# A conditioned transformer block on one core: the first norms of batches 1 to 3 spread over three engines, and another order and other buffers at the passage to the MLP

## What was changed

The first norms of batches 1 to 3: GpSimd also works out minus mean times inverse deviation (`shift`), ScalarE does the scaling of `aff` and all of `hat0` as one activation per tile, GpSimd multiplies by gamma and adds to the residual; VectorE keeps the moments. ScalarE and VectorE get these at new places in their lists, and for `n` of 7 and 11 GpSimd does the low halves of the probabilities after the normalising.

The passage: the first pieces of the MLP weights are loaded into `w1_first`, over the dead weights of the heads, and `w2_first`, over the dead Q and K, instead of `raw`; batch 2's input is loaded earlier; the transposes `X` of batches 1 to 3 (here and in the first pass for the MLP) stand in pairs between other products; the `res` and `hat1` of batches 1 to 3 get other places; GpSimd's order there is new; and the high halves of the MLP's hidden tiles move from VectorE to ScalarE.

```diff
 def pe_order():
...
-    steps += hh(0, 0, 2) + d(NH - 3) + hh(0, 2, 4) + d(NH - 2) + x(1, 1) + z(0, 0, 2) + d(NH - 1) + z(0, 2, 4)
-    steps += hh(1) + [("Y", G - 1, B - 1, i) for i in range(TT)] + x(1, 2)
-    steps += z(1, 0, 2) + hh(2) + z(1, 2, 4) + x(1, 3) + z(2) + hh(3)
+    y3 = [("Y", G - 1, B - 1, i) for i in range(TT)]
+    steps += hh(0, 0, 2) + d(NH - 3) + hh(0, 2, 4) + x(1, 1, 0, 2) + d(NH - 2) + x(1, 1, 2, 4)
+    steps += z(0, 0, 2) + d(NH - 1) + z(0, 2, 4) + hh(1)
+    steps += y3[:2] + x(1, 2, 0, 2) + y3[2:3] + x(1, 2, 2, 4) + y3[3:]
+    steps += z(1, 0, 2) + hh(2) + z(1, 2, 3) + x(1, 3, 0, 2) + z(1, 3, 4) + x(1, 3, 2, 4) + z(2) + hh(3)
...
-def put_stage0(b, sums, affs, hats):
+def put_norm(b, sums, scaled, moments, hats):
+
     for _i in range(TT):
         put(DVE_EXTRA, sums[_i], ("sum", b, _i))
-        put(DVE_EXTRA, affs[_i], ("aff", b, _i), ("mom", b, _i))
-        put(DVE_EXTRA, hats[_i], ("hat0", b, _i))
-
-
-put_stage0(1, [("V", 0, 0, 1)] * 4, [("V", 0, 0, 2)] * 2 + [("V", 0, 0, 3)] * 2, [("S", 2, 3)] * 4)
+        put(ACT_EXTRA, scaled, ("scaled", b, _i))
+        put(DVE_EXTRA, moments[_i], ("mom", b, _i))
+        put(ACT_EXTRA, hats, ("hat0", b, _i))
+
+
+put_norm(1, [("V", 0, 0, 1)] * 4, ("S", 0, 3), [("S", 1, 3)] * 2 + [("Q", 2)] * 2, ("S", 2, 3))
 for _b in (2, 3):
     _n = HG * _b
-    _y, _v = clump_tiles(_n - 1)
-    put_stage0(_b, [("O", _n - 8)] * 2 + [("O", _n - 7)] * 2, [("O", _n - 6), ("O", _n - 5)] + [("S", _n - 1, 3)] * 2,
-               [_v[1]] * TT)
-RES_AT = [clump_tiles(NH - 9)[0], clump_tiles(NH - 5)[0], [("Z", 0, i) for i in range(TT)],
-          [("Y", G - 1, B - 1, i) for i in range(TT)]]
-HAT1_AT = [[("O", NH - 10)] * 2 + [("O", NH - 9)] * 2, [("V", G - 1, B - 1, i) for i in range(TT)],
-           [("H", 1, i) for i in range(TT)], [("H", 2, i) for i in range(TT)]]
+    _v = clump_tiles(_n - 1)[1]
+    put_norm(_b, [("O", _n - 8)] * 2 + [("O", _n - 7)] * 2, ("O", _n - 6), [("S", _n - 1, 3)] * 2 + [_v[0]] * 2, _v[1])
+RES_AT = [clump_tiles(NH - 9)[0], clump_tiles(NH - 5)[0], clump_tiles(NH - 1)[1],
+          [("Y", G - 1, B - 1, TT - 1)] * 2 + [("Z", 1, 0), ("Z", 1, 1)]]
+HAT1_AT = [[("O", NH - 10)] * 2 + [("O", NH - 9)] * 2, clump_tiles(NH - 1)[0],
+           [("Z", 0, i) for i in range(TT)], [("H", 2, i) for i in range(TT)]]
...
+                if n == NH - 1:
+                    sp.wait_ge(m_done, AT[("K", n)] + 1)
+                    sp.dma_start(w1_first[:, :, :], w1_v[0]).then_inc(mlp_loaded[0], 16)
                     sp.wait_ge(xx_stored, 32)
-                    load_raw(w1_v[0], R_MLP)
-                if n == NH - 1:
-                    load_raw(w2_v[0], R_MLP + 1)
+                    load_x_back(2)
+                    sp.wait_ge(s_done, TT * NH)
+                    sp.dma_start(w2_first[:, :, :], w2_v[0]).then_inc(mlp_loaded[1], 16)
...
+            def inverse_std_and_shift(call):
+
+                inverse_std(call)
+                shifts[0] += 1
+                nc.gpsimd.tensor_scalar(shift[:, :], mean_var[:, :, 0], -1.0, 1.0, ALU.mult, ALU.mult).then_inc(mean_neg, 1)
+                pool.wait_ge(mean_neg, shifts[0])
+                pool.wait_ge(rstd_ready, call + 1)
+                nc.gpsimd.tensor_tensor(shift[:, :], shift[:, :], rstd[:, :], ALU.mult).then_inc(shift_ready, 1)
+
+            def gamma_and_x(b):
+
+                for i in range(TT):
+                    pool.wait_ge(z_scaled, TT * (b - 1) + i + 1)
+                    nc.gpsimd.tensor_tensor(raw[:, i, :], raw[:, i, :], wide[:, 0, :], ALU.mult).then_inc(z_gamma, 1)
+                for i in range(TT):
+                    at = TT * b + i
+                    pool.wait_ge(z_gamma, TT * (b - 1) + i + 1)
+                    pool.wait_ge(xb_done, at + 1)
+                    nc.gpsimd.tensor_tensor(acc[:, at, :], acc[:, at, :], raw[:, i, :], ALU.add).then_inc(x_added, 1)
...
                 if n == 0:
-                    inverse_std(2)
+                    inverse_std_and_shift(2)
...
+                if n == 0:
+                    gamma_and_x(1)
                 if n == 1:
-                    inverse_std(3)
+                    inverse_std_and_shift(3)
...
-                if n in (7, 11):
-                    inverse_std(2 * (b + 1) + 1)
+                if n in (6, 10):
+                    gamma_and_x(b + 1)
...
+            add_xx(2, range(2))
+
+            def w2_pieces(*pieces):
+                split_pieces(MO, FFN_AT[0][1], R_MLP + 1, pieces, src=w2_first)
+
+            used("V", G - 1, B - 1, TT - 1)
+            w2_pieces(0, 1)
+            for j in range(TT):
+                low_part(NH - 3, j)
+            w2_pieces(2)
+            for j in range(TT):
+                low_part(NH - 2, j)
+            inverse_std(2 * B + 2)
+            add_xx(2, range(2, TT))
+            w2_pieces(3)
+            for j in range(TT):
+                low_part(NH - 1, j)
+            add_xx(3, range(TT - 1))
+            inverse_std(2 * B + 3)
+            add_xx(3, range(TT - 1, TT))
...
+                elif kind == "scaled":
+                    b, i = n, tile[2]
+                    if i == 0:
+                        act.wait_ge(shift_ready, 2 * b - 1)
+                    nc.scalar.activation(raw[:, i, :], raw[:, i, :], ACT.Identity, bias=shift[:, i:i + 1],
+                                         scale=rstd[:, i:i + 1]).then_inc(z_scaled, 1)
+                elif kind == "hat0":
+                    b, i = n, tile[2]
+                    if i == 0:
+                        act.wait_ge(shift_ready, 2 * b)
+                    nc.scalar.activation(raw[:, i, :], acc[:, TT * b + i, :], ACT.Identity, bias=shift[:, i:i + 1],
+                                         scale=rstd[:, i:i + 1]).then_inc(hat_done, 1)
...
+                    act.wait_ge(gelu_done, at + 1)
+                    nc.scalar.copy(hid(n)[:, HI, j, :], x4[:, j, :]).then_inc(h_hi, 1)
...
                 elif kind == "H":
                     j = tile[2]
                     at = 4 * n + j
-                    dve.wait_ge(gelu_done, at + 1)
-                    v.tensor_copy(hid(n)[:, HI, j, :], x4[:, j, :]).then_inc(h_hi, 1)
                     dve.wait_ge(h_hi, at + 1)
```

More of the change, by code:

```diff
@@ L140 @@
     put(DVE_EXTRA, ("S", _n, 3), ("inv", _n, 1), ("inv", _n, 2))
-    put(DVE_EXTRA, _next[0], ("inv", _n, 3), ("turn", _n, 0))
-    put(DVE_EXTRA, clump_tiles(_n)[1][2] if _n in (7, 11) else _next[1],
-        ("turn", _n, 1), ("turn", _n, 2), ("turn", _n, 3))
-def put_stage0(b, sums, affs, hats):
+    _late = ("V", 0, 0, 3) if _n == 1 else clump_tiles(_n)[1][2] if _n in (7, 11) else _next[1]
+    put(DVE_EXTRA, _next[0], ("inv", _n, 3))
+    put(DVE_EXTRA, _late if _n in (7, 11) else _next[0], ("turn", _n, 0))
+    put(DVE_EXTRA, _late, ("turn", _n, 1), ("turn", _n, 2), ("turn", _n, 3))
+def put_norm(b, sums, scaled, moments, hats):
     for _i in range(TT):
         put(DVE_EXTRA, sums[_i], ("sum", b, _i))
-        put(DVE_EXTRA, affs[_i], ("aff", b, _i), ("mom", b, _i))
-        put(DVE_EXTRA, hats[_i], ("hat0", b, _i))
-put_stage0(1, [("V", 0, 0, 1)] * 4, [("V", 0, 0, 2)] * 2 + [("V", 0, 0, 3)] * 2, [("S", 2, 3)] * 4)
+        put(ACT_EXTRA, scaled, ("scaled", b, _i))
+        put(DVE_EXTRA, moments[_i], ("mom", b, _i))
+        put(ACT_EXTRA, hats, ("hat0", b, _i))
+put_norm(1, [("V", 0, 0, 1)] * 4, ("S", 0, 3), [("S", 1, 3)] * 2 + [("Q", 2)] * 2, ("S", 2, 3))
 for _b in (2, 3):
     _n = HG * _b
-    _y, _v = clump_tiles(_n - 1)
-    put_stage0(_b, [("O", _n - 8)] * 2 + [("O", _n - 7)] * 2, [("O", _n - 6), ("O", _n - 5)] + [("S", _n - 1, 3)] * 2,
-               [_v[1]] * TT)
-RES_AT = [clump_tiles(NH - 9)[0], clump_tiles(NH - 5)[0], [("Z", 0, i) for i in range(TT)],
-          [("Y", G - 1, B - 1, i) for i in range(TT)]]
-HAT1_AT = [[("O", NH - 10)] * 2 + [("O", NH - 9)] * 2, [("V", G - 1, B - 1, i) for i in range(TT)],
-           [("H", 1, i) for i in range(TT)], [("H", 2, i) for i in range(TT)]]
+    _v = clump_tiles(_n - 1)[1]
[4 more added lines that the diff above has]
+           [("Z", 0, i) for i in range(TT)], [("H", 2, i) for i in range(TT)]]
 for _b in range(B):
@@ L190, in build @@
         row_sum = sb("row_sum", [P, TT])
-        W = sb("W", [P, 4, 2, 4, 512], F32R)
+        heads_w = ExitStack()
+        W = sb("W", [P, 4, 2, 4, 512], F32R, stack=heads_w)
+        heads_w.close()
+        sb("w1_first_below", [P, MK, 2, 4, 512])
+        w1_first = sb("w1_first", [P, 4, 512])
+        sb("w1_first_above", [P, 2 * (4 - MK) - 1, 4, 512])
         raw = sb("raw", [P, 4, 512])
@@ L236, in build @@
         xx_in = sb("xx_in", [P, 2, TT, D])
-        QK = sb("QK", [P, 2, 2, S], F32R)
+        scores_in = ExitStack()
+        QK = sb("QK", [P, 2, 2, S], F32R, stack=scores_in)
+        scores_in.close()
+        w2_first = sb("w2_first", [P, 4, 512])
         hid0 = W[:, MK]
@@ L242, in hid @@
             return hid0 if u == 0 else (probT[:, 0:2], V)[u % 2]
+        shift = sb("shift", [P, TT])
```

(52 more changed lines are left out.)

## The computation

```python
# layer 0: one vector per batch, added to all its tokens, then a norm
proj = attended @ Wo.T                 # (B, 1, 512), from 8 block sums of x
y    = x + proj
x    = x + layernorm(y) * gamma + beta                 # first norm
# layer 1
ada  = cond @ ada_w + ada_b            # shift1, scale1, gate1, shift2, scale2, gate2
x1   = layernorm(x) * (1 + scale1) + shift1            # second norm
q, k, v = split(x1 @ qkv_w + qkv_b)    # 16 heads of 128
a    = softmax(q @ k.T / sqrt(128)) @ v
x    = xin + x + gate1 * (a @ out_w + out_b)           # xin: what layer 1 got
x2   = layernorm(x) * (1 + scale2) + shift2            # third norm
x    = xin + x + gate2 * (gelu(x2 @ w1 + b1) @ w2 + b2)
```

## Baseline

| | before |
|---|---|
| median of 3 runs | 1535.91 us |
| profiled execution, own time | 1537.82 us |
| profiled execution, span | 1536.1 us |
| TensorE busy, share of the span | 1474.4 us, 96% |
| VectorE busy | 895.2 us, 58% |
| GpSimd busy | 775.3 us, 50% |
| ScalarE busy | 566.7 us, 37% |
| TensorE's share of the chain that ended last | 80% |
| VectorE's share of that chain | 10% |

### Its profile

One profiled execution on the slowest core, in us unless ns is written; L12 is line 12 of the kernel. 1 busy time (PEld: TensorE's weight loads), 2 busy tenths in 40 slices (PEclk: granted clock), 3 DMA queues, 4 the chain that ended last, 5 costly groups with the idle time before them and its releaser, 6 DMA issues.

```text
span 1536.1 us, 17897 instructions
## 1 busy us (share of the span) xinstructions
PE 1474.4 (96%) x6414; PEld 1189.9 (77%) x6414; DVE 895.2 (58%) x1573; ACT 566.7 (37%) x1166; POOL 775.3 (50%) x803
## 2 busy tenths in 40 slices
PE   4798999999999999999999999999999899999998
PEld 2286777778888888888888888888887788888886
DVE  5668869654564745546455464678666634333356
ACT  1035445454353533536344362533643221111110
POOL 2846848277573638739255783754765305122000
PEclk9899999999999999999999999999999899999999
DMA  9456866775754655756374484847576475333343
GB/s 323 141 146 188 256 162 168 206 233 178 205 165 137 193 159 169 233 164 207 98 219 155 153 266 138 240 131 212 156 251 175 164 249 204 110 107 112 110 131 103
DMA packets 217992, 273.31 MB, mean 178 GB/s; under 512 B 12320, under 2 KB 143456, under 8 KB 214824
## 3 DMA queue, kind: packets, MB, share of 16 engines
q1 hardware_dynamic: 181040, 205.05, 45.0%
q10 hardware_dynamic: 36864, 67.13, 13.4%
HBM read 175.60 MB, written 96.53 MB: 177 GB/s over the span
## 4 chain that ended last, share of the span: by engine, by line
PE 80%; DVE 10%; ACT 3%; DMA 2%; POOL 2%; ACTq 1%; issue 1%; SPq 1%; DVEq 0%; POOLq 0%
PE ps_m L1169 59%; PE ps_s L1169 19%; ACT prob L853 2%; DVE stats L943 1%; DVE prob L1058 1%; DVE acc L970 1%; DVE raw L891 1%; ACTq L810 1%; DMA probT<-p_mid 1%; DVE raw L967 1%; PE ps_m L1177 1%; POOL probT L708 1%; DVE QK L1007 1%; DMA p_mid<-prob 1%; DMA raw<-x_mid 1%
## 5 line engine op out<-in xcount | busy, mean ns | idle before, releaser
L708 POOL TENSOR_TENSOR probT<-probT 128x512 fp32r<-128x512 f32 x256 | 326.7, 1312 | 320.9 <-ACT probT L862 320.2
L1169 PE MATMUL ps_m<-xT,W 128*128 128x512 f32 x1536 | 360.1, 390 | 0.3 <-DVE xT L1005 0.3
L1169 PEld LDWEIGHTS ps_m<-xT,W 128*128 128x128 f32 x1536 | 288.6, 188 | 61.3 <-DVE xT L1005 1.4
L702 POOL TENSOR_SCALAR prob<-prob,row_inv 128x512 f32<-128x512 f32 x256 | 175.7, 708 | 58.6 <-DVE row_inv L1053 58.0
L853 ACT ACTIVATE prob<-ps_s,neg_max 128x512 f32<-128x512 f32 x256 | 172.8, 689 | 81.9 <-DVE neg_max L1048 58.9
L1169 PE MATMUL ps_s<-QK 128*128 128x512 f32 x768 | 188.2, 393 | 6.9 <-DVE QK L1007 6.9
L1169 PE MATMUL ps_m<-probT,V 128*128 128x512 f32 x768 | 185.3, 390 | 0.7 <-POOL probT L708 0.7
L1169 PE MATMUL ps_m<-W,O 128*128 128x512 f32 x768 | 179.7, 393 | 5.0 <-DVE V L1005 5.0
L802 ACT ACTIVATE QK<-ps_m,cols 128x512 fp32r<-128x512 f32 x128 | 87.6, 695 | 258.3 <-PE ps_m L1169 258.1
L1007 DVE SCALAR_TENSOR_TENSOR QK<-ps_m,cols,QK 128x512 fp32r<-128x512 f32 x128 | 95.5, 746 | 146.2 <-ACT QK L802 146.1
L1169 PE MATMUL ps_m<-W,xT 128*128 128x512 f32 x768 | 177.1, 389 | 0.0
(11 more groups left out here) (135 smaller groups left out, 1337.9 us busy)
## 6 DMA issues: line engine op xcount, KB each, us to landing
p_mid<-prob SPq DMA_DIRECT2D x256, 256.0 KB, 5.5
probT<-p_mid ACTq DMA_DIRECT2D x256, 256.0 KB, 4.3
xT<-xT_mid SPq DMA_DIRECT2D x96, 512.0 KB, 6.5
xT_mid<-xT SPq DMA_DIRECT2D x8, 2048.0 KB, 7.5
raw<-in_L_cond_qkv_w SPq DMA_DIRECT2D x12, 1024.0 KB, 6.3
raw<-in_L_cond_ffn_w SPq DMA_DIRECT2D x8, 1024.0 KB, 9.0
acc<-in_x SPq DMA_DIRECT2D x4, 1024.0 KB, 8.2
ada_raw<-in_L_cond_ada_w SPq DMA_DIRECT2D x4, 1024.0 KB, 11.3
```

The costliest lines, as they stand in the source:

```text
L702: nc.gpsimd.tensor_scalar(prob_tile(n, t), prob_tile(n, t), row_inv[:, t:t + 1], 1.0, ALU.mult, ALU.mult).then_inc(norm_done, 1)
L708: nc.gpsimd.tensor_tensor(low, f(low), f(probT[:, HI, j, :]), ALU.subtract).then_inc(c_lo, 1)
L1169: last = mm(out_ap, stationary(a, k), moving(c, k), start=(k == 0 and n == 0), stop=(k == last_k - 1 and n == len(PAIRS) - 1))
```

## On the chip

The edit hardly moved the run time (+0.49%).

The changed kernel took 1542.15 us, the median of 5 runs (1540.89 to 1543.49), beside 1534.66 us of the kernel before in the same session. The ratio is 1.0049 with a 95% interval of 1.0037 to 1.0062: 7.5 us slower. The profiled execution took 1541.75 us, its span is 1540.0 us. The execution that was profiled of the kernel before took 1537.82 us, 3.2 us above its median, so the two traces lie 3.9 us apart and not 7.5.

What follows compares the result with a forecast made beforehand. TensorE was taken to bound the kernel almost everywhere, leaving a ceiling of about 38 us. Norms (10 to 12) and passage (9 to 10) sum to about 20 us: 1535.9 less 20 is 1516 us, between 1505 and 1530.

Steps and rivals of the forecast that it cites:

- the first norms: From 115 to 340 us, TensorE waits for VectorE; taking 8.4 us per batch off VectorE returns 10 to 12 of 22 us.
- the passage to the MLP: From 1140 to 1246 us: 9 to 10 of 16 us back, part of it returned clock.
- the norms come earlier and weights wait less for `raw`: From 1140 to 1246 us: counted with the paired transposes for 9 to 10 of 16 us together, no size of its own.
- a chain through ScalarE and VectorE: From 1140 to 1246 us: paired transposes hide it behind products, within the 9 to 10 us expected there.
- The transposes in pairs: From 1140 to 1246 us: they hide a ScalarE and VectorE chain behind products, part of the 9 to 10 us.
- such a lump for batch 1: From 115 to 340 us: batch 1's scaling stands ahead of head 1's K and Q on ScalarE; no separate size.
- The way to the other side: GpSimd's 10 us lumps hold normalising and low halves, 6 us per batch, about 1545 us; 0.06 for slower by over 0.2%.
- The copies moved to ScalarE: The MLP's copies lie where TensorE never waits; no gain or loss counted.

## Looking back

### Why the prediction was wrong

The forecast was 1516 us, 20 us faster: 10 to 12 us from the first norms and 9 to 10 us from the passage to the MLP. The kernel took 1542.15 us, 7.5 us more than before.

**The main cause.** The change hung the residual step of batch 2 on VectorE between the low halves of V's last four tiles. That step waits for batch 2's input, whose load is issued at 1122.5 us behind stores and other loads in the same queue. VectorE idled for 10.1 us with V's low halves behind it, TensorE waited 12.5 us for them, and its mean granted clock from 1140 to 1160 us, behind these waits, was 0.68, between its two levels of 1.2 and 2.4 GHz, where before it was 1.00. The windows of that stretch, before and after (start, end and length, the busy time of TensorE, its weight loads, VectorE, ScalarE and GpSimd, then the granted clock):

```profile
1140.00:1160.00 20.00, 19.29 (x88) 15.37 (x87) 11.97 (x12) 10.02 (x16) 18.10 (x16) 1.00 0.70 223
1140.00:1160.00 20.00, 14.38 (x48) 10.65 (x47) 12.96 (x19) 7.12 (x11) 13.22 (x12) 0.68 0.73 171
```

At the same time GpSimd, which gets the first MLP weights only at 1130 us, does residual sums and second weights ahead of the low halves of the next head's probabilities. Either alone holds TensorE about as long: moving the residual step alone, the wait for V vanished and 10.0 us of waiting for GpSimd took its place (1539.8 us); putting back GpSimd's order alone, 11.1 us of waiting for V stayed (1539.2 us). With both undone, the kernel took 1530.3 us, 0.31% faster than before. Issuing the load ahead of the stores was not tried.

**The step that failed: "the norms come earlier and weights wait less for `raw`; I expect 9 to 10 of 16 us".** The passage was counted as a sure gain; with its part of the change alone the kernel took 1548.2 us, 0.67% slower than before, some 10 us. An earlier place in the order was taken for an earlier time. The own buffers did not bring the weights much sooner: GpSimd's first split began at 1130.1 us, against 1133.3 before, while TensorE came 7.4 us sooner. What held the load in the changed kernel was not the buffer but the queue ahead of it: TensorE's last products with the weights that the load overwrites ended at 1104.3 us, but the load is issued at 1119.25 us, behind four stores, where the kernel before issued it at 1116.1 us, ahead of them.

Undoing the residual step's place and GpSimd's order takes the loss away and does not bring the 9 to 10 us: with both undone the ratio is 0.9969, with the norms' part of the change alone it is 0.9967. By their traces the kernel with both undone reaches the first `Z` 3.4 us later than the one with the norms alone (1162.83 against 1159.46 us), the `Z` of batch 1 3.1 us sooner (1200.10 against 1203.22), and then waits 3.5 us at the transposes of batch 3. GpSimd's two passes over low halves that begin at 1140.90 and 1152.45 us take 6.59 and 6.35 us there, against 5.23 and 5.21 us at the same place before; whether VectorE's residual steps beside them are the reason was not tried.

**What the profile before already said.** The prediction counted on hiding a chain through ScalarE and VectorE; in TensorE's waits of before, GpSimd has 0.7 us at the passage. The chain that ended last, of the same trace of before, from 1140 to 1165 us (start, length, what; SPq is SyncE's DMA queue, and its line 418 loads batch 2's input), runs through GpSimd:

```profile
1143.13 4.88 POOL probT L708 x4
...
1153.22 5.17 POOL probT L708 x4
...
1159.51 1.33 POOL W L640
...
1163.29 0.30 SPq L418
...
1164.58 7.79 DMA raw<-x_mid
```

From 1143 to 1163 us the chain is GpSimd, with no gap over 0.33 us. It leads to the buffer `raw`: when GpSimd has split the last weights in it, batch 2's input is loaded there, and VectorE's residual steps and the transposes of batch 2, for which TensorE waits from 1202 us on, hang on that load. This link the change cut, with the own buffers. What it left is that GpSimd works there almost without a break and came just in time: the 0.7 us are two waits of TensorE for low halves of probabilities, 0.25 and 0.46 us. In front of just such passes the change put residual sums.

**The transposes in pairs: right at batch 2.** From the first `Z` to the `Z` of batch 1 the changed kernel makes up 5.7 us on the kernel before; the waits and the slow clock at batch 2's transposes are gone. A new wait of 3.5 us at batch 3's transposes takes back part of it: at the `Z` of batch 2 the changed kernel is 4.0 us behind, at that of batch 1 it was 2.8.

**The first norms: right in kind, about half in size.** Expected were 10 to 12 us. With this part alone the kernel is 0.33% faster, about 5 us; when attention's last head comes, its profile is 4.8 us ahead of the one of before, and that of the whole changed kernel 7.4 us. VectorE lost the work that was counted, 25 us: its busy time from 115 to 340 us fell from 166.4 to 140.7 us. But batch 2's scaling stands on ScalarE ahead of head 6's exponentials, and right behind the issue of four loads; in front of that head's scores is the largest wait of the stretch. The timeline of the changed kernel:

```profile
171.44 3.78 ACTq L875 DMA_DIRECT2D probT<-p_mid  x4
175.27 2.93 ACT L924 ACTIVATE raw<-raw,shift,rstd 128x512 f32<-128x512 f32 x4 [5.92 <-issue]
178.11 0.67 ACT L918 ACTIVATE prob<-ps_s,neg_max 128x512 f32<-128x512 f32 x1
...
182.28 5.42 PE L1252 MATMUL ps_s<-QK 128*128 128x512 f32 x12 [5.45 <-DVE QK L1092]
```

ScalarE sat idle for 5.92 us, most of it while its queue issued the loads, and the scaling then took 2.93 us more. TensorE waited 5.45 us, where the kernel before waited 1.90 and 0.58 us in the same place, and then ran twelve matmuls in 5.42 us where they take 2.88 at full clock, near the pace of the lower level. The prediction named such a lump for batch 1 and gave it no price of its own; it went by ScalarE's 113 of 225 us. How much of what is missing the scaling makes up, and how much the issue of the loads, was not tried.

**The way to the other side** that was named, GpSimd's 10 us lumps in the first norms at 6 us per batch, did not happen: TensorE's idle time from 115 to 340 us fell from 17.8 to 10.7 us. The slower time came from the part that was counted as a sure gain.

**The copies moved to ScalarE: right.** TensorE has no gap from 1246 to 1530 us, before or after. The first copies lie ahead of 1246 us, in the passage; what they cost there was not tried alone.

### What to carry to other kernels

Before hanging a step that waits for a load into an engine's strict order, look at when that load is issued and what stands ahead of it in its queue; everything behind the step inherits the wait. Read the chain that ended last beside the waits, and follow it to what it leads to: an engine that shows 0.7 us of waits can be 20 us of the chain, by way of a buffer and a load. An experiment that relieves one of two chains of equal length shows only a small part of what both hide. A stretch's mean load does not price a lump; its neighbours in the queue at that moment do.

### What the runs showed of the hardware that was not expected

Four stores of probabilities took SyncE 11.36 us to issue at 1107.8 us (14.51 us for the same four in the kernel before); four of the same form at 1052.15 us took it 3.37 us:

```profile
1052.15 3.37 SPq L453 DMA_DIRECT2D p_mid<-prob  x4
```

The windows of the two stretches, the slow one first (the last three numbers are TensorE's granted clock, the busy share of the DMA engines and the GB/s moved):

```profile
1100.00:1120.00 20.00, 20.00 (x90) 16.54 (x89) 12.21 (x25) 8.74 (x21) 12.44 (x14) 1.00 1.00 329
1052.00:1056.00 4.00, 4.00 (x19) 3.34 (x18) 1.39 (x3) 0.59 (x1) 0.00 (x0) 1.00 1.02 206
```

The DMA engines were fully taken in both, so that does not tell the two apart. What differs is what SyncE had issued just ahead: transfers of 1, 2 and 1 MB from 1101.17 to 1105.94 us in the slow case, four of 256 KB from 1045.55 us in the other. That this is the reason was not tried. Shown is that issuing is not a small constant, and that the load behind these stores in the same queue was issued only when they were.

VectorE's addition of two operands in SBUF takes 0.69 us alone and up to 1.64 us while GpSimd works, in the changed kernel's timeline:

```profile
1141.62 0.69 DVE L1066 TENSOR_TENSOR acc<-acc,raw 128x512 f32<-128x512 f32 x1
1142.35 0.69 DVE L1026 BATCH_NORM_STATS2 stats<-acc 128x6 f32<-128x512 f32 x1
...
1144.32 1.58 POOL L664 TENSOR_TENSOR W<-w_first,W 128x512 fp32r<-128x512 f32 x1
1144.81 1.64 DVE L1066 TENSOR_TENSOR acc<-acc,raw 128x512 f32<-128x512 f32 x1
```

The Trainium skill, page "SBUF — State Buffer", section "Summary: rules for kernel authors", says that when VectorE has two SBUF inputs while GpSimd reads SBUF, the second to issue blocks until the first is done. The trace agrees: the addition, begun 0.5 us into GpSimd's subtraction, is 0.95 us longer than alone; the moments at 1142.35 us, with one input, keep their 0.69 us beside a sum that GpSimd begins at 1142.39. How much of the passage's loss is due to this was not tried.
